# Other PSUM banks for six row maxima of the second attention and for two experts of the last batch

### Which function is being tuned?

```python
# the second small attention ("attention 1" of the kernel), inside _L1_ffn_ref
scores = jnp.einsum('bhqd,bhkd->bhqk', q, k) / jnp.sqrt(jnp.float32(HD))
scores = jnp.where(causal, scores, -jnp.inf)
attn = jax.nn.softmax(scores, axis=-1)          # needs the maximum of each row
o = jnp.einsum('bhqk,bhkd->bhqd', attn, v)
x = x + o.transpose(0, 2, 1, 3).reshape(b, s, L) @ w_up
# the experts: 8 of them, 128 -> 256 -> 128, all computed, two kept by the gate
hid = jax.nn.silu(jnp.einsum('td,edf->tef', t, w1)) * jnp.einsum('td,edf->tef', t, w3)
y_e = jnp.einsum('tef,efd->ted', hid, w2)
y = jnp.einsum('ted,te->td', y_e, gate)
```

### Which lines change?

Of the maxima beside the second attention's steps, numbers 32 to 37 alternate between banks 7 and 6 in place of 7 and 4; from 38 on it is 7 and 4 as before. And in the last batch, experts 4 and 5 get a pair of banks for each of their two pieces, as all other experts have, in place of one pair for both; in the other batches they keep the one pair.

```diff
--- before.py
+++ after.py
@@ -103,6 +103,8 @@
 def smax_bank(a, n):
 
     early, late = (((0, 1, 2), (4, 5)), ((2, 3), (7, 4)))[a]
+    if a == 1 and AHEAD[a] <= n < AHEAD[a] + MT_AT:
+        late = (7, O_BANK)
     banks = early if n < AHEAD[a] else late
     return banks[n % len(banks)]
 
@@ -201,9 +203,9 @@
     return list(range(lo, split)), list(range(split, hi))
 
 
-def two_pairs(e):
-
-    return e < MAX_FROM or e >= MAX_TO
+def two_pairs(section, e):
+
+    return section == "last" or e < MAX_FROM or e >= MAX_TO
 
 
 def beside_places():
@@ -249,7 +251,7 @@
     state = {}
 
     def begin(section):
-        state.update(plan={}, uses=[0] * PLACES, signals=[0] * PLACES, order=[])
+        state.update(section=section, plan={}, uses=[0] * PLACES, signals=[0] * PLACES, order=[])
         plans[section] = (state["plan"], state["uses"], state["signals"])
 
     def use(place, *key, signalled=True):
@@ -264,7 +266,7 @@
 
     def expert(kind, e, *piece):
         if kind == "hidden" and piece[1] == 0:
-            use(1 + piece[0] if two_pairs(e) else 2, "ehid", e, piece[0])
+            use(1 + piece[0] if two_pairs(state["section"], e) else 2, "ehid", e, piece[0])
         if kind == "output" and piece[0] == 0:
             use(BANK + 6 + e % 2, "ey", e)
 
@@ -1652,7 +1654,7 @@
                 if t == 0:
                     product(b, "ey", e)
 
-                    for fc in range(FC1 if two_pairs(e) else 1):
+                    for fc in range(FC1 if two_pairs(b.section, e) else 1):
                         pe.wait_ge(*drain(b, "ehid", e, FC1 - 1 - fc))
                 for fc in range(FC1):
                     ins = pe.matmul(psum[:, k, t * P:(t + 1) * P],
```

### What does the profiler show before the change?

How to read it: one execution, slowest core, us unless ns; L and a number is a source line. 1 busy time by engine, 2 the same in 40 slices (tenths; PEclk the granted TensorE clock), 3 DMA queues, 4 the chain that set the end, 5 groups by cost and what they waited for, 6 DMA issues and landing times.

```text
span 997.6 us, 22773 instructions
## 1 busy us (share of the span) xinstructions
PE 877.3 (88%) x9249; PEld 539.9 (54%) x9368; DVE 555.8 (56%) x1533; ACT 465.5 (47%) x842; POOL 171.2 (17%) x327
## 2 busy tenths in 40 slices
PE   3489689799989999899999999889998999989787
PEld 1135366466554666556554656647455556646554
DVE  4372346665684445664686355664768264665344
ACT  1235277454336377543425567644415647745221
POOL 3000255001000164100000145300100035400000
PEclk9799699999999999999999999989999999999799
DMA  7400010000400020000400011000310011000000
GB/s 263 142 2 16 8 41 3 2 2 17 50 1 2 1 66 9 3 2 2 64 1 2 2 48 26 3 2 2 44 22 2 2 31 32 3 2 2 1 0 11
DMA packets 22743, 23.30 MB, mean 23 GB/s; under 512 B 5232, under 2 KB 21488, under 8 KB 22128
## 3 DMA queue, kind: packets, MB, share of 16 engines
q1 hardware_dynamic: 20192, 19.42, 8.6%
q10 hardware_dynamic: 2448, 2.43, 0.8%
HBM read 9.26 MB, written 1.05 MB: 10 GB/s over the span
## 4 chain that ended last, share of the span: by engine, by line
PE 69%; DVE 13%; ACT 6%; issue 5%; POOL 4%; DMA 2%; ACTq 1%; SPq 0%; DVEq 0%; POOLq 0%
PE psum L1645 11%; PE psum L1555 8%; PE psum L1521 6%; DVE maxima L1254 6%; PE psum L1540 5%; PE psum L1788 5%; PE psum L1658 4%; PE psum L1855 3%; PE psum L1594 3%; PE psum L1524 3%; PE psum L1822 2%; PE psum L1796 2%; PE psum L1543 2%; DVE wide L1352 2%; PE psum L1585 2%
## 5 line engine op out<-in xcount | busy, mean ns | idle before, releaser
L1254 DVE TENSOR_REDUCE maxima<-psum 128x1 f32<-128x128 f32 (+3 forms) x512 | 229.7, 484 | 93.3 <-PE psum L1524 92.2
L916 ACT ACTIVATE probs<-psum 128x1024 f32<-128x1024 f32 (+3 forms) x256 | 173.6, 705 | 175.2 <-PE psum L1543 174.0
L1521 PE MATMUL psum<-ks,qs 128*128 128x512 bf16 (+3 forms) x465 | 131.6, 303 | 33.4 <-DVE maxima L1254 15.7
L1645 PE MATMUL psum<-hT,w_w 128*128 128x512 f32 x256 | 125.0, 612 | 3.8 <-DVE wide L1352 3.4
L1524 PE MATMUL psum<-hidden,ident_b 128*128 128x128 bf16 x512 | 109.5, 223 | 15.1 <-DVE maxima L1254 8.7
L1521 PEld LDWEIGHTS psum<-ks,qs 128*128 128x128 bf16 x512 | 49.7, 98 | 126.6 <-DVE maxima L1254 81.5
L1540 PE MATMUL psum<-qs,ks 128*128 128x256 bf16 (+3 forms) x488 | 106.7, 300 | 11.6 <-DVE maxima L1254 5.2
L1555 PE MATMUL psum<-probs,v_aug 128*12 128x512 f32 (+3 forms) x1024 | 94.8, 443 | 0.0
L757 POOL TENSOR_TENSOR var_eps<-mv,w_eps 128x4 f32<-128x4 f32 x8 | 1.6, 202 | 470.5 <-DVE mv L1196 470.5
L1074 ACT ACTIVATE a_bd<-sT 32x256 f32<-32x256 f32 x192 | 78.8, 410 | 2.3
L1658 PEld LDWEIGHTS psum<-w_w,wide 128*128 128x128 f32 x512 | 64.2, 192 | 23.9 <-issue 19.3
(11 more groups left out here) (153 smaller groups left out, 1245.0 us busy)
## 6 DMA issues: line engine op xcount, KB each, us to landing
w_w<-in_w SPq DMA_DIRECT2D x3, 1024.0 KB, 8.6
qs<-parts SPq DMA_DIRECT2D x48, 64.0 KB
ks<-parts SPq DMA_DIRECT2D x36, 64.0 KB
w_qkv<-in_qkv SPq DMA_DIRECT2D x1, 1536.0 KB, 6.8
qs<-parts SPq DMA_DIRECT2D x48, 32.0 KB
ks<-parts SPq DMA_DIRECT2D x48, 32.0 KB
x_sb<-in_x SPq DMA_DIRECT2D x4, 256.0 KB, 3.0
qs<-m_hi SPq DMA_DIRECT2D x64, 2.0 KB
```

The source lines that it names most:

```text
L916: act.activation(probs[:, n % P_RING, :, 0:width], psum[:, k:k + R, 0:width], ACT.Exp, scale=(1.0 / HD0, 1.0 / HD1 ** 0.5)[a])\
L1254: dve.tensor_reduce(maxima[:, g % 2, at:at + 1], s, AX.X, ALU.max)\
L1521: pe.matmul(psum[:, k, 0:(t + 1) * P], qs[:, C * r + c, t * P:(t + 1) * P], ks[:, c, 0:(t + 1) * P], start=True, stop=True)
L1645: ins = pe.matmul(psum[:, k + i, :], w[("w1", "w3")[i]][:, e, fc * P:(fc + 1) * P], hT[:, :], start=True, stop=True)
```

### What were the times without the change?

| what | value |
|---|---|
| median of 3 runs | 999.6 us (996.03 to 999.95) |
| profiled execution | 999.46 us, span 997.6 us |
| granted TensorE clock, mean | 0.969 |
| PE busy | 877.3 us (88%) |
| DVE busy | 555.8 us (56%) |
| ACT busy | 465.5 us (47%) |
| L1254, a row maximum on DVE | 512 times, 484 ns on average |
| chain that ended last, by engine | PE 69%, DVE 13%, ACT 6%, issue 5%, POOL 4% |

### What was predicted before the run?

PE was taken to bound the kernel where both edits act, through waits for banks. Savings of 4.0 + 2.5 + 3.1 = 9.6 us from 999.6, with a little left for new DVE waits, gave 991 us, 985 to 996.5 in 8 of 10.

### What happened to the run time?

Faster: a run takes 0.92% less time than it did.

| | before | after |
|---|---|---|
| median | 996.33 us (5 runs, 996.03 to 999.95) | 988.78 us (5 runs, 985.9 to 990.68) |
| ratio of the runs, 95% interval | | 0.9908 [0.9881, 0.9936] |
| span of the profiled execution | 997.6 us | 984.0 us |
| mean granted clock of it | 0.969 | 0.979 |

The kernel is faster by 0.9% (0.6 to 1.2%), which is 9.2 us of 996.3. The two profiled executions lie further apart, 13.6 us: the one after was the fastest of its five.

What follows compares the result with a forecast made beforehand.

Steps and rivals of the forecast that it cites:

- The wait for the copy of hy goes: Start of second attention's paired steps: PE's four waits for bank 4, one a batch, 4.9 us in all, vanish with bank 6.
- 1.0 us a batch comes through: Second attention's paired steps, still paced by DVE's reductions into two banks: about 1.0 us a batch saved, 4.0 us in all.
- The clock: After the bank wait: three of four batches lose 1.7 us to low clock; the shorter gap prevents half, 2.5 us; uncertain.
- The experts: Last batch, experts 4 and 5: two bank pairs hide SiLU and product under PE's next 2.6 us, saving 3.1 us.
- The other side: Paired steps: gap given back to DVE waits, low clock unchanged; only 3.1 us remain, 996.5 us; within 0.5% had chance 0.24.

### Why was the prediction right, and where its sizes were off?

The prediction was 991 us, between 985 and 996.5, with 0.73 for faster by over 0.5%; the kernel took 988.78 us, 0.9908 [0.9881, 0.9936] of the time before. The main cause is the wait for a bank at the start of the second attention's paired steps, with the clock that fell behind it: with the six maxima moved alone the kernel took 991.57 us against 998.32, by the ratio of the runs 6.6 us less (3.9 to 9.2). The rest is the experts: with their two pairs of banks alone it took 994.48 us, 3.4 us less (1.5 to 5.4).

- **The wait for the copy of hy goes.** Said: PE stands 1.2 us a batch because the second maximum beside the steps takes bank 4, from which ACT has not yet copied the last values of the hierarchical attention (hy). This held: the wait for that copy, 4.9 us in four, has no line left in the changed kernel's waits. About 0.2 us of each was a product without a record; by its weight loads PE stood 1.13 us.
- **1.0 us a batch comes through, the rest is lost to DVE's pace.** This term was too large: 0.78 us, by stretches at full clock of 229.93 us before and 229.15 after, 3.1 us in all and not 4.0. Two waits account for it. The next maximum but one waits 0.33 us for DVE, as foreseen. The other was overlooked: the transposition of the maxima uses bank 6 as well, and waits there for the reduction of maximum 37. With only one of the six maxima moved, and the experts' edit kept, the transposition came 3.07 us after the copy's start in place of 4.30, and a stretch took 228.72 us: all of the 1.2 us.
- **The clock: 2.5 us.** The prediction took the low stretches behind the gap to be a result of it, and half of them to go. The direction held. In three profiled executions without the gap (the changed kernel, the six maxima moved alone, one maximum moved with the experts' edit) the granted clock was 1.00 in the 12 us from the copy's start in all 12 batches. With the gap filled by products of no use it was 1.00 in all 4, with the wait's end unmoved. With the gap as it was, it fell in 4 batches of 8 (three in the kernel before, one with the experts' edit alone). "Half" was too little, since all went; but the profiled execution before had more of it than a typical one, and the two misses partly cancel. Between the two profiles these stretches make about 5.2 us: 1.6 in the second batch, 2.1 in the third (3.5 less the 1.4 of a low stretch far from the gap) and 1.5 in the fourth. Over all runs, filling the gap gave 3.2 us (1.2 to 5.3), and moving the six maxima gave 6.6 (3.9 to 9.2), 3.5 more than the gap's 3.1. The mean granted clock agrees with both: 0.970 over 20 runs of the kernel before and 0.974 over 10 with the gap filled. In the profiled execution before, the low clock behind the gap took 0.007 off the mean and cost 5.2 us, so 0.004 is worth about 3 us, which is an estimate.
- **The experts: 3.1 us.** Said: SiLU and product of one piece hide under the next 2.6 us of PE. Measured 3.15 in the chain, 12.16 us in place of 15.31, all PE.
- **The other side.** It was feared that the low clock comes all the same and the gap is given back. Neither happened: the batches after the change take 229.15, 229.14 and 229.16 us.

The measured 9.2 us are thus 3.1 of the gap, 3.15 of the experts and, as what remains, about 3 of the clock. The forecast's 4.0, 2.5 and 3.1 came to 9.6, of which 1 us was held back for new waits of DVE: the gap was taken 0.9 too large and the clock about 0.5 too small, and the sum came out closer than its two uncertain terms. The time itself lies below the forecast because the kernel before, 999.6 us by three runs, is 996.33 by five. The 13.6 us between the two profiles are 3.1, 3.15, 5.2 of clock behind the gap, 1.4 of a low stretch elsewhere, and 0.7 ahead of the first copy.

Inside such a stretch of the kernel before, a 2 us window shows 0.50, which is 1.2 GHz (last line below); the batches without a low stretch show 1.00, which is 2.4 GHz. The Trainium skill, TensorE: Matmul & The Clock Gate, in Part 1: The HAM clock gate, says the same: the gate has two settings, half rate and full rate, set by how busy PE has been. Its section "A second HAM failure mode: psum-queue depth-cycling" says that short idles of PE between groups of products, as banks are gone through, can be enough to make the gate swing. The trace agrees: behind an idle of 1.13 us at a bank wait the clock fell in 4 of 8 batches, and in none of 16 without the wait or with it filled.

In one batch the fall is seen within the idle. The window from 648 us shows 0.81 and the next 0.50, which puts the fall at about 649.9, while PE's next weight load comes at 650.22. In the other three batches it fell 1.4 to 2.4 us after PE had started again, behind a second idle, of 0.62 us, in which PE waited for DVE. With the first gap filled that second wait stood as before and the clock stayed.

```profile
648.00:651.00 3.00, 1.64 (x35) 1.46 (x30) 0.80 (x3) 1.08 (x2) 0.00 (x0) 0.81 0.02 5
651.00:653.00 2.00, 1.53 (x9) 0.74 (x8) 1.63 (x4) 0.00 (x0) 0.00 (x0) 0.50 0.00 0
```

### What carries over to other kernels?

When a product waits for a bank whose reader starts only after PE's own last write, try another bank for the first use after it, and for that one alone: here the first of three uses brought 1.2 us a batch, and the other two took 0.4 back, because a later product lives in the same bank. A short stop of PE costs more than its length where the clock may fall behind it, so price it from batches at full clock first and add the clock as a term of its own, with a range. Don't take the clock's share from one pair of profiles: here it was 6.6 us between two profiles (5.2 behind the gap, 1.4 elsewhere) and some 3 over many runs. The mean granted clock of every run, 0.970 against 0.974, shows the same with less noise than the times.

### What was not expected of the hardware?

The same instructions with the same idle of 1.13 us lost the clock in three batches of one execution and in one of another. A batch that loses it in one execution keeps it in another: the first batch kept it in the kernel before and lost it (0.82 and 0.75 over two windows of 4 us) with the experts' edit alone, which does nothing there. A second place, some 175 us after the copy in the batch, also fell in five of the six profiled executions, with the gap and without it. In the kernel before:

```profile
822.00:826.00 4.00, 3.18 (x34) 1.89 (x34) 2.04 (x5) 3.09 (x7) 3.77 (x7) 0.74 0.23 58
826.00:830.00 4.00, 4.00 (x85) 2.37 (x85) 1.38 (x5) 2.73 (x6) 1.05 (x2) 0.83 0.19 48
```

It cost 1.4 us where it stood alone: with the experts' edit alone, that stretch between two copies took 231.33 us against 229.93. And 1.1 us of extra products on PE in each batch, put where it stood idle, cost nothing: 229.96 us against 229.93. They brought 3.2 us (1.2 to 5.3) through the clock.
